# A third attention stage rebuilt as a software pipeline, and the last routed feed forward moved ahead of the shared one

### Which function is being tuned?

```python
x = x + jnp.tanh(g_xattn[2]) * _L2_xattn_ref(_layernorm(x, axis=-1), ctx_2048, ...)
x = x + jnp.tanh(g_ffn[2]) * _L2_ffn_ref(_layernorm(x, axis=-1), ...)
...
def _L2_xattn_ref(Z, kv, decay, W_in, b_in, W_out, b_out, gamma, beta):
    K = jax.nn.sigmoid(decay)
    x = jnp.einsum('btd,ed->bte', kv, W_in) + b_in
    def scan_fn(s, xt):
        s = K * s + xt
        return (s, s)
    _, states = lax.scan(scan_fn, s0, jnp.swapaxes(x, 0, 1))
    proj = jnp.einsum('btd,ed->bte', jnp.swapaxes(states, 0, 1), W_out) + b_out
    summary = jnp.mean(proj, axis=1, keepdims=True)
    y = Z + summary
    return (y - mean(y)) / jnp.sqrt(var(y) + LN_EPS) * gamma + beta
...
def _L3_ffn_ref(x, W_g, Wg, Wu, Wd, Ws_gate, Ws_up, Ws_down):
    shared = jax.nn.silu(x @ Ws_gate) * (x @ Ws_up) @ Ws_down
    scores = jax.nn.softmax(xf @ W_g, axis=-1)
    ...                     # the best 2 of 8 experts, weighted by their scores
    return routed.reshape(B, S, D) + shared
```

### What was edited?

The third attention becomes a software pipeline: in each step VectorE leaves tile i, takes the second norm of tile i+1 and enters tile i+2, GpSimd gathers for tile i+5, makes three inverse roots at once and adds beta, and TensorE spreads the summary row over a tile by one matmul. The sum over the context moves into the first attention (its loads, ten small VectorE operations and 16 matmuls). The last routed feed forward runs before the shared one; the shared one then gathers the routed rows, adds them, and writes each output tile as it is done, and the last stage goes. ROUTE splits one group of two tiles, SENDS follows it, and the second attention takes every second entry from SENDS, since one step may now list three tiles.

```diff
-ROUTE = ((0, 4), (4, 4), (8, 4), (12, 2), (14, 1), (15, 1))
-SENDS = {4: (0, 1), 5: (2, 3), 8: (4, 5), 9: (6, 7), 12: (8, 9), 13: (10, 11), 14: (12, 13), 15: (14,)}
+ROUTE = ((0, 4), (4, 4), (8, 4), (12, 1), (13, 1), (14, 1), (15, 1))
+SENDS = {4: (0, 1), 5: (2, 3), 8: (4, 5), 9: (6, 7), 12: (8, 9), 13: (10, 11, 12), 14: (13,), 15: (14,)}
...
+                        if j == 4:
+                            sp.dma_start(pick_last, d["pick"]).then_inc(ctx_all_in.up(), 16)
+                            sp.dma_start(ctx_all, d["ctx"].rearrange("t p n -> p t n")).then_inc(ctx_all_in.up(), 16)
...
+                        if T - 2 <= i <= T:
+                            sum_context(range(T)[(i - T + 2) * 6:(i - T + 3) * 6])
+                        if i == T + 1:
+                            turn_context()
+
+                    def sum_context(tiles):
+                        if 0 in tiles:
+                            pe.wait_ge(proj_out.sem, proj_out.at(2 * T))
+                            pe.wait_ge(ctx_all_in.sem, ctx_all_in.at(2))
+                            pe.wait_ge(ctx_weighed.sem, ctx_weighed.at(1))
+                        for t in tiles:
+                            mm = nc.tensor.matmul(ps[0:B, KV, 0:D], selector[:, B - 2 - 2 * t:2 * B - 2 - 2 * t], ctx_all[:, t, :],
+                                                  start=(t == 0), stop=(t == T - 1))
+                        if T - 1 in tiles:
+                            mm.then_inc(ctx_summed.up(), 1)
+
+                    def turn_context():
+                        pe.wait_ge(ctx_taken.sem, ctx_taken.at(1))
+                        pe.wait_ge(gate_step.sem, gate_step.at(2 * T))
+                        for k in range(KC):
+                            mm = nc.tensor.transpose(ps[:, GATE, k * B:(k + 1) * B], summed[0:B, k * P:(k + 1) * P], ident[0:B, 0:B])
+                        mm.then_inc(ctx_turned.up(), 1)
...
+                        if i == T - 6:
+                            weigh_context()
+
+                    def weigh_context():
+                        n = [0]
+
+                        def then(ins):
+                            n[0] += 1
+                            ins.then_inc(step.up(), 1)
+                            dve.wait_ge(step.sem, step.at(n[0]))
+
+                        dve.wait_ge(keep_made.sem, keep_made.at(1))
+                        dve.wait_ge(ctx_all_in.sem, ctx_all_in.at(2))
+                        nc.vector.memset(selector, 0.0)
+                        then(nc.vector.tensor_scalar(keep, keep, 1.0, None, ALU.add))
+                        then(nc.vector.reciprocal(keep, keep))
+                        then(nc.vector.tensor_copy(geo_in, keep.to_broadcast([P, L])))
+                        then(nc.vector.tensor_tensor_scan(geo, geo_in, ones[:, 0:L], 0.0, ALU.mult, ALU.add))
+                        then(nc.vector.tensor_reduce(total, geo, AX.X, ALU.add))
+                        nc.vector.tensor_scalar(ctx_bias[:], col("b_in", 0, 2), total, None, ALU.mult)
+                        then(nc.vector.tensor_tensor(geo_in, geo, pick_last, ALU.mult))
+                        then(nc.vector.tensor_reduce(decay_sum, geo_in, AX.X, ALU.add))
+                        nc.vector.tensor_scalar(selector[:, B - 2:B], col("batch_of", 0, 2), decay_sum, None, ALU.mult
+                                                ).then_inc(ctx_weighed.up(), 1)
...
-                        for t in SENDS.get(i - 2, ())[b:b + 1]:
+                        for t in SENDS.get(i - 2, ())[b::2]:
...
+                    def fetch(j):
+                        pool.wait_ge(added.sem, added.at(max(0, j - 2)))
                         for a in range(TOP):
                             nc.gpsimd.indirect_dma_start(
+                                y_buf[:, j % 3, a, :], None, slot_y,
+                                bass.IndirectOffsetOnAxis(ap=slots[:, a, j:j + 1], axis=0)).then_inc(y_in3[j % 3].up(), 16)
+
+                    def inverse_roots(i):
+                        u, c = i % 2, columns(i)
+                        pool.wait_ge(var_made.sem, var_made.at(i + 3))
+                        nc.gpsimd.tensor_tensor(rstd[:, u, c], var[:, u, c], half[:].to_broadcast([P, c.stop - c.start]), ALU.pow
+                                                ).then_inc(rstd_made.up(), 1)
+
+                    def add_beta(j):
+                        pool.wait_ge(added.sem, added.at(j + 1))
+                        pool.wait_ge(rows_made.sem, rows_made.at(1))
+                        pool.wait_ge(x_made.sem, x_made.at(max(0, j - 1)))
+                        nc.gpsimd.tensor_tensor(xb[:, j % 2], x[:, j, :], beta, ALU.add).then_inc(xb_made.up(), 1)
+
+                    def body(i):
+                        if there(i + 5):
+                            fetch(i + 5)
+                        if there(i + 2):
+                            add_beta(i + 2)
+                        if columns(i):
+                            inverse_roots(i)
+                        for t in SENDS.get(i - 2, ()):
+                            send(pool, t, layer, norm_out.done)
+
+                    for j in range(3):
+                        fetch(j)
+                    over_bodies(body)
...
+                    pe.wait_ge(state_made.sem, state_made.at(1))
+                    for k in range(KC):
+                        mm = nc.tensor.matmul(ps[0:B, HEAD, 0:D], state[:, k, :], w_out[:, k, :], start=(k == 0), stop=(k == KC - 1))
+                    mm.then_inc(out_made.up(), 1)
+                    pe.wait_ge(summary_made.sem, summary_made.at(1))
+
+                    def spread_summary(j):
+                        pe.wait_ge(y2_made.sem, y2_made.at(max(0, j - 1)))
+                        nc.tensor.matmul(ps[:, S + j % 2, 0:D], spread[0:B, j * P:(j + 1) * P], summary[0:B], start=True, stop=True
+                                         ).then_inc(spread_made.up(), 1)
+
+                    def turn_out(j):
+                        pe.wait_ge(norm_out.done.sem, norm_out.done.at(j + 1))
+                        pe.wait_ge(turned_out.sem, turned_out.at(j))
+                        turn(pe, xn2[:, j, :], TURN).then_inc(turned.up(), 1)
+
+                    def route_out(j):
+                        pe.wait_ge(turned_out.sem, turned_out.at(j + 1))
+                        pe.wait_ge(tile_done.sem, tile_done.at(j))
+                        rank_before(pe, j, LOGITS)
+                        for k in range(KC):
+                            mm = nc.tensor.matmul(ps[:, LOGITS, 0:E], xT[:, k, :], router_w[:, layer, k, :],
+                                                  start=(k == 0), stop=(k == KC - 1))
+                        mm.then_inc(logits_made.up(), 1)
+
+                    def body(i):
+                        if there(i + 2):
+                            spread_summary(i + 2)
+                        if there(i - 2):
+                            route_out(i - 2)
+                        if there(i - 1):
+                            turn_out(i - 1)
+
+                    over_bodies(body)
+                    rank(pe, len(ROUTE) - 1, LOGITS)
...
+                    def add_first(j):
+                        dve.wait_ge(y_in3[j % 3].sem, y_in3[j % 3].at(TOP * (j // 3) + TOP))
+                        nc.vector.scalar_tensor_tensor(
+                            out=x[:, j, :], in0=y_buf[:, j % 3, 0, :], scalar=weight[:, 0, j:j + 1], in1=x[:, j, :],
+                            op0=ALU.mult, op1=ALU.add).then_inc(half_added.up(), 1)
+
+                    def add_other(j):
+                        dve.wait_ge(half_added.sem, half_added.at(j + 1))
+                        nc.vector.scalar_tensor_tensor(
+                            out=x[:, j, :], in0=y_buf[:, j % 3, 1, :], scalar=weight[:, 1, j:j + 1], in1=x[:, j, :],
+                            op0=ALU.mult, op1=ALU.add).then_inc(added.up(), 1)
+
+                    def add_summary(j, u):
+
+                        dve.wait_ge(spread_made.sem, spread_made.at(j + 1))
+                        nc.vector.scalar_tensor_tensor(
+                            out=y2[:, j % 2], in0=x[:, j, :], scalar=rstd[:, u, ENTER:ENTER + 1], in1=ps[:, S + j % 2, 0:D],
+                            op0=ALU.mult, op1=ALU.add).then_inc(y2_made.up(), 1)
+
+                    def scale(j, u):
+                        nc.vector.scalar_tensor_tensor(
+                            out=scaled, in0=y2[:, j % 2], scalar=mv[:, u, SECOND, 0:1], in1=gamma,
+                            op0=ALU.subtract, op1=ALU.mult).then_inc(t_made.up(), 1)
+
+                    def leave(j, u):
+                        dve.wait_ge(t_made.sem, t_made.at(j + 1))
+                        dve.wait_ge(xb_made.sem, xb_made.at(j + 1))
+                        nc.vector.scalar_tensor_tensor(
+                            out=x[:, j, :], in0=scaled, scalar=rstd[:, u, SECOND:SECOND + 1], in1=xb[:, j % 2],
+                            op0=ALU.mult, op1=ALU.add).then_inc(x_made.up(), 1)
+
```

(143 more changed lines are left out.)

235 lines of the change are left out of this document (36 added, 199 removed).

### What does the profiler show before the change?

One profiled execution on the slowest core, in us unless ns is written; L12 is line 12 of the kernel. 1 busy time (PEld: TensorE's weight loads), 2 busy tenths in 40 slices (PEclk: granted clock), 3 DMA queues, 4 the chain that ended last, 5 costly groups with the idle time before them and its releaser, 6 DMA issues. The chain is left out here.

```text
span 1986.4 us, 28555 instructions
## 1 busy us (share of the span) xinstructions
PE 1494.8 (75%) x8025; PEld 1007.3 (51%) x8025; DVE 985.0 (50%) x2763; ACT 516.2 (26%) x1305; POOL 545.5 (27%) x762
## 2 busy tenths in 40 slices
PE   4988485288888885999974533995888888789990
PEld 3766364154555453566644422553556556556550
DVE  4767433276767664111114763223776867542223
ACT  1111032034444443222220000332333333112330
POOL 1233301755575624000013563001123132200006
PEclk9978598589989887899995555997877877689995
DMA  7867543122332323111124111335001010000324
GB/s 242 283 222 275 175 120 95 60 95 85 97 104 87 104 66 102 43 44 48 45 86 136 37 48 53 86 94 169 19 22 34 24 38 20 30 11 22 96 86 132
DMA packets 148966, 180.52 MB, mean 91 GB/s; under 512 B 16241, under 2 KB 133201, under 8 KB 148689
## 3 DMA queue, kind: packets, MB, share of 16 engines
q1 hardware_dynamic: 77040, 88.49, 14.8%
q10 hardware_dynamic: 59488, 56.64, 8.2%
q0 software_dynamic: 12288, 33.57, 5.2%
HBM read 97.11 MB, written 81.53 MB: 90 GB/s over the span
## 5 line engine op out<-in xcount | busy, mean ns | idle before, releaser
L2046 PE MATMUL ps<-ffn_w,work 128*128 (+1 forms) x908 | 338.6, 506 | 10.4 <-DVE work L2153 4.8
L262 PE MATMUL ps<-ident,work 128*128 128x128 f32 x536 | 124.0, 321 | 222.8 <-DVE work L249 111.6
L2158 DVE TENSOR_TENSOR work<-work,ps 128x176 f32<-128x176 f32 (+3 forms) x172 | 72.7, 423 | 323.1 <-ACT work L2092 323.1
L2065 PE MATMUL ps<-ffn_w,work 128*128 (+3 forms) x798 | 216.3, 390 | 2.2 <-ACT work L2102 1.4
L2046 PEld LDWEIGHTS ps<-ffn_w,work 128*128 128x128 f32 x908 | 163.5, 195 | 106.6 <-issue 77.8
L262 PEld LDWEIGHTS ps<-ident,work 128*128 128x128 f32 x536 | 68.0, 155 | 287.2 <-issue 164.6
L982 ACT ACTIVATE ffn_w<-ps 128x512 f32<-128x512 f32 x256 | 147.2, 597 | 180.4 <-PE ps L883 172.9
L254 POOL TENSOR_TENSOR work<-work,half 128x1 f32<-128x1 f32 x144 | 79.9, 563 | 395.7 <-DVE work L243 345.2
L1073 DVE TENSOR_REDUCE work<-ps 128x4 f32<-128x1024 f32 (+1 forms) x160 | 156.7, 998 | 56.7 <-PE ps L870 54.8
L2092 ACT ACTIVATE work<-ps 128x176 f32<-128x176 f32 (+3 forms) x172 | 66.3, 386 | 353.3 <-PE ps L2046 323.5
L1892 POOL DMA_INDIRECT slot_x<-xn,slots x128 | 128.0, 1000 | 100.2 <-DVE slots L1865 44.7
(11 more groups left out here) (227 smaller groups left out, 2515.6 us busy)
## 6 DMA issues: line engine op xcount, KB each, us to landing
work<-slot_x SPq DMA_DIRECT2D x156, 128.0 KB, 2.3
slot_y<-work ACTq DMA_DIRECT2D x156, 128.0 KB, 2.5
slot_x<-work ACTq DMA_DIRECT2D x17, 1024.0 KB, 6.5
slot_y<-work ACTq DMA_DIRECT2D x17, 1024.0 KB, 8.8
work<-qk_parts SPq DMA_DIRECT2D x128, 96.0 KB
ffn_w<-in_up SPq DMA_DIRECT2D x16, 512.0 KB, 4.3
ffn_w<-in_down SPq DMA_DIRECT2D x56, 128.0 KB, 5.1
qk_parts<-work SPq DMA_DIRECT2D x16, 384.0 KB, 3.0
```

The lines of the kernel that those rows point to most:

```text
L262: mm = nc.tensor.transpose(ps[:, bank, at + k * P:at + (k + 1) * P], src[:, k * P:(k + 1) * P], ident[:])
L2046: mm = nc.tensor.matmul(ps[:, bank, 0:n], xT[u][:, k, :], w, start=(k == 0), stop=(k == KC - 1))
L2065: mm = nc.tensor.matmul(ps[:, Y + u, 0:D], hT[u][0:n, k, :], w, start=(k == 0), stop=(k == len(cs) - 1))
```

### What were the times without the change?

| | |
|---|---|
| time, median of 3 runs | 1987.17 us (1977.24 to 1991.88) |
| the profiled execution's own time | 1988.23 us |
| its span | 1986.4 us |
| TensorE matmul / VectorE / ScalarE / GpSimd busy | 75% / 50% / 26% / 27% |
| granted TensorE clock, mean | 0.829 of full speed |

### Faster or slower?

The kernel now needs 5.1% less time.

The change makes the kernel faster by about 100 us: 1882.07 us (median, 1877.17 to 1888.25) against 1982.20 us (1974.61 to 1991.88) for the kernel before on the same chip, a ratio of 0.949 with a 95% interval of 0.944 to 0.955. The forecast was 1910 us, 1875 to 1945.

The account below looks back on a forecast made before the run. The prediction took VectorE to bound the third attention's new loop, with GpSimd nearly as busy. Savings of 57 and 41 us less costs of 8, 10 and 3 gave 77 us: 1910 us, range 1875 to 1945.

Parts of the forecast that it names:

- The third attention, forecast 197 to 140 us: Third attention: the stage falls from 196.9 us to 140 us, 57 us saved.
- The head: Start of the third attention: without the context sum, 10 us for waiting on two weights and a few small steps.
- 98 us of VectorE work: Third attention's loop: passes, statistics, small operations and routing take about 6.1 us a tile, 98 us for 16 tiles.
- 12 for sends ahead of the roots: Third attention's loop: 12 us added because sends stand in GpSimd's queue ahead of the next inverse roots.
- 20 of fill and drain: Third attention's loop: some 20 us to fill and drain the pipeline.
- VectorE should bound the loop: Third attention's loop: VectorE sets its pace at about 6.1 us a tile, with GpSimd nearly as much.
- The last layer, forecast 33 us net: Last layer to the end: 41 us saved by hiding gathers and output, 8 us given back at the routed start.
- the forecast left 4: End of the kernel: only the last tile's output, about 4 us, stays of the 44.7 us.
- The charge for the routed feed forward's start: Last layer: the routed feed forward must wait for tables and rows at its start, 8.1 us.
- The first attention, forecast 10 us longer: First attention: 16 matmuls and 2 MB of loads in a busy stretch cost 10 us.
- The extra routing groups: Routing: the extra groups cost 3 us.
- The way to the other side: Third attention: 20 queue-bound steps of 11 us keep 230 us; first attention loses 20: 2008 us; chance of slower 0.02.

### Why was the prediction right?

**The main cause.** Of the 100 us that the medians differ by (1982.2 to 1882.1), 58 come from the third attention (196.9 us to 138.9) and 40 from the last layer's feed forwards to the end (240.4 us to 200.0). Each was shown alone: with the third attention put back as it was, and the context sum with it, the stage was 195.9 us again and the kernel took 1949.3 us; with the last layer put back in its old order, the stretch to the end was 240.7 us and the kernel took 1926.7. The forecast had both mechanisms. It put the gain at 77 us, about 23 too little: 13 in the first attention (10 longer forecast, about 3 shorter measured), 7 in the last layer and 3 for routing. The other 5 us between 1910 and 1882 are that the kernel before was timed at 1987 us for the forecast and at 1982 beside the changed one.

**The third attention, forecast 197 to 140 us.** Measured 138.9, but terms that make it up were wrong and cancelled: that the stage comes out within 1 us is partly luck.
- The head was put at 10 us after 33.5; it is 11.8. Taking the context sum out of it gives 14.0 of the 21.7 (with the sum put back at the head of the pipeline the first tile started after 25.8 us and the loop was unchanged); the other 7.7 come with the new head, and which part of it gives them was not tried.
- The loop was put at 98 us of VectorE work, 12 for sends ahead of the roots in GpSimd's queue, and 20 of fill and drain: 130. It is 127.1, because the misses in two of these cancel. VectorE's work is 80.6 us, not 98: I added the durations of single instructions, and these add up to about 101 us in the trace too, but records in a row overlap. Passes that do not need each other's result last 0.48 us and start 0.40 us apart. The 12 us for sends ahead of the roots were about right: with the 30 sends left out VectorE waited 13.5 us less for the roots (25.4 to 11.9). The rest, for which I had 20, is 33.0. Of this 8.4 us are a wait at the stage's end, between VectorE's last routing step and the feed forward, which the forecast did not name; without the sends it is 0.3 us. The kernel before shows 10.4 us at the same place. In all the sends cost 21.1 us: without them the stage was 117.8 us, with the same VectorE work.
- "VectorE should bound the loop" was half true. 17.4 us of VectorE additions put into the loop lengthened the stage by 9.7 us, so VectorE's work counts in part. In other steps VectorE waits for the inverse roots, which stand behind up to four sends and two gathers, 1.27 us each, in GpSimd's queue: four steps of 9.6, 9.2, 7.0 and 6.6 us fell to 5.2, 5.3, 4.7 and 4.7 when the sends were left out.
- The loop's gain of 36 us has two sources: VectorE has less to do (80.6 us instead of 105.7) and idles less (46.5 us instead of 57.7). The added work lengthened the stage by 0.56 us for each us of additions, or 0.67 for each us of VectorE's busy time; by these the first is worth about 14 to 17 us and the overlap of steps 19 to 22. That is an estimate, from work added and not taken away.

**The last layer, forecast 33 us net.** It gained 40.4. The last stage's 44.7 us, in which rows were gathered and added and the output was written, with no matmuls left to hide it, became 2.2 us after the shared feed forward's last tile; the forecast left 4. The charge for the routed feed forward's start, now first after the attention, was right: 8.1 us from the stage's start to its first tile (VectorE's first copy), where the shared one had its first matmul after 0.7. Missed were 3.8 us that the old order already spent at the routed one's start, from the shared one's last addition to that same copy, and 1.5 us by which the shared one itself is shorter (72.4 to 70.9 us). The new shared one no longer copies each tile before its matmuls; that this makes the 1.5 was not tried. Sum: 42.5 + 3.8 + 1.5 - 7.4 = 40.4.

**The first attention, forecast 10 us longer for 16 matmuls and 2 MB of loads.** This is the step that failed. With the sum in it the stage took 232.3 to 232.8 us in four kernels and 236.0 in a fifth; without it 236.3 to 237.0 in three. So the sum cost nothing, and the stage is likely about 3 us shorter (means 233.3 and 236.6). About 2 of the 3 us are in the tail that has the sum's matmuls: from the next-to-last group of 128x64 matmuls to the stage's end it is 40.3 to 41.8 us in all five kernels with the sum and 43.0 to 43.3 in all three without. The forecast called the stretch busy, but the sum was put into this tail, where TensorE waits: in 25 us of it TensorE was busy for 18.2 us before and 21.8 after. The granted clock there is a mix of the levels 1.2 and 2.4 GHz, 0.68 of full speed on average before and 0.93 after. The Trainium skill ("TensorE: Matmul & The Clock Gate", Part 1) says that the clock follows how busy TensorE has recently been; the trace agrees, with 0.83 to 0.93 in the five kernels with the sum and 0.60 to 0.74 in the three without. That the clock makes the gain is not shown. The tail's last group of 128x64 matmuls takes 3.65 us before and 2.61 after, but 3.65 again in two kernels with the sum whose stage is as short (232.8 us), and the clock was not tried by itself.

**The extra routing groups, forecast 3 us.** With the two lists of groups and sends as before the kernel took 1883.4 us against 1882.1: no such charge can be seen, and the finer split brings nothing either.

**The way to the other side** was that GpSimd's queue would make each of 20 steps wait until it lasted 11 us, for 2008 us in all (its terms add up to 2010). Two steps do come close, at 9.6 and 9.2 us, but only four have sends ahead of their roots, and the steps without run at 4.7 to 5.9.

### What carries over to other kernels?

An in-order queue that carries both bulk DMA issues and a small result on the critical chain charges the chain for every issue ahead of it: here four sends and two gathers put 7.4 us ahead of a 0.9 us operation, and VectorE had other work for only a part of it and waited 5.2 us. So price the queue's order step by step, not its busy share, and look at a stage's end too, where the last issues held the next stage up for 8 us. A last stage that only moves data is nearly free once it runs tile by tile beside a stage with matmuls (44.7 us became 2.2). When the order of stages changes, subtract the start-up that the old order paid in the middle (here 3.8 us) from the one that the new order pays at its head (8.1). Small matmuls moved into a stretch where TensorE waits can cost nothing. For independent passes in a row take the distance between starts (here 0.40 us) and not the duration (0.48 us).

### What did the runs show of the hardware that was not expected?

A VectorE addition with two inputs in on-chip memory took up to twice as long when it met a GpSimd addition. Timeline of the kernel after, early in the loop, GpSimd's line

```profile
1047.40 0.73 POOL L1283 TENSOR_TENSOR work<-x,att_w 128x256 f32<-128x256 f32 x1
```

and VectorE's:

```profile
1047.44 0.98 DVE L1354 SCALAR_TENSOR_TENSOR x<-work,weight,x 128x256 f32<-128x256 f32 x1
```

It takes 0.48 us at other times (as at 1094.98, with a DMA issue on GpSimd), and its mean over the loop is 608 ns. The Trainium skill ("SBUF — State Buffer", section "SBUF: two separate sides") says that VectorE with two such inputs and a GpSimd operation that reads this memory take a pair of ports in turn, for a whole instruction. The trace agrees in direction and nearly in size: the addition is 0.50 us longer, while the GpSimd operation had 0.69 us left to run. Five of the 16 meet one in this way, and each is longer by about 0.2 us less than the GpSimd addition had left (0.20 longer with 0.39 left, 0.44 with 0.62). Over 16 tiles this is (608 - 480) ns times 16, about 2 us of VectorE's time in the loop.
